# Two query tiles moved into the fills of attention, and two output-projection weight loads queued later

**Profiler page.** One profiled execution on the slowest core, in us unless ns is written; L12 is line 12 of the kernel. 1 busy time (PEld: TensorE's weight loads), 2 busy tenths in 40 slices (PEclk: granted clock), 3 DMA queues, 4 the chain that ended last, 5 costly groups with the idle time before them and its releaser, 6 DMA issues.

```text
span 1995.3 us, 38657 instructions; the slowest of 8 cores (1983.4 to 1995.3 us)
## 1 busy us (share of the span) xinstructions
PE 1918.0 (96%) x13456; PEld 897.9 (45%) x13456; DVE 1267.6 (64%) x2081; ACT 1098.8 (55%) x1243; POOL 171.1 (9%) x265
## 2 busy tenths in 40 slices
PE   5999899999999999999999999999999999999998
PEld 3544444444444445444444444444444444444443
DVE  5623566666666667666666666666666565768677
ACT  2325789888888873544444444444444362526250
POOL 2001111110000100000010000000101000001010
PEclk8999999999999999999999999999999999999999
DMA  9627633332225427788878767766668587678966
GB/s 238 191 43 125 114 68 73 75 81 50 49 65 92 111 66 229 154 157 156 149 148 150 143 133 134 138 127 127 127 129 135 138 295 236 185 226 250 279 205 223
DMA packets 83178, 290.19 MB, mean 145 GB/s; under 512 B 11056, under 2 KB 11056, under 8 KB 69040
## 3 DMA queue, kind: packets, MB, share of 16 engines
q0 software_dynamic: 22080, 148.91, 41.0%
q1 hardware_dynamic: 60912, 138.81, 21.1%
HBM read 394.64 MB, written 60.82 MB: 228 GB/s over the span
## 4 chain that ended last, share of the span: by engine, by line
PE 90%; DVE 4%; DMA 3%; issue 2%; ACT 0%; DVEq 0%; ACTq 0%; POOLq 0%; SPq 0%
PE PS_B L743 14%; PE PS_C L743 14%; PE PS_A L743 11%; PE PS_D L601 6%; PE PS_B L835 5%; PE PS_C L835 5%; PE PS_D L543 5%; PE PS_D L835 4%; PE PS_A L835 4%; PE PS_D L632 3%; PE PS_D L613 3%; PE PS_B L535 3%; PE PS_A L522 3%; DMA arena<-wq 2%; PE PS_B L582 2%
## 5 line engine op out<-in xcount | busy, mean ns | idle before, releaser
L743 PE MATMUL PS_B<-arena 128*128 128x512 bf16 x1280 | 303.9, 380 | 0.3 <-DVE arena L1225 0.3
L743 PE MATMUL PS_C<-arena 128*128 128x512 bf16 x1280 | 291.9, 379 | 0.0
L989 ACT ACTIVATE arena<-arena 128x1024 bf16<-128x1024 bf16 x160 | 161.4, 1051 | 206.1 <-PE PS_C L835 98.4
L916 ACT ACTIVATE arena<-arena 128x1024 bf16<-128x1024 bf16 x256 | 254.7, 1046 | 0.0
L743 PE MATMUL PS_A<-arena 128*128 128x512 bf16 x1024 | 231.8, 379 | 1.0 <-DVE arena L1255 1.0
L1182 DVE TENSOR_TENSOR arena<-arena 128x1024 bf16<-128x1024 bf16 x320 | 215.5, 682 | 2.2 <-ACT arena L916 2.2
L743 PEld LDWEIGHTS PS_B<-arena 128*128 128x128 bf16 x1280 | 125.5, 98 | 152.2 <-issue 2.1
L743 PEld LDWEIGHTS PS_C<-arena 128*128 128x128 bf16 x1280 | 125.2, 98 | 151.0
L902 ACT ACTIVATE arena<-PS_B 128x1024 bf16<-128x1024 f32 x171 | 174.7, 1021 | 30.5 <-PE PS_B L582 28.0
L902 ACT ACTIVATE arena<-PS_A 128x1024 bf16<-128x1024 f32 x171 | 174.6, 1021 | 29.8 <-PE PS_A L582 26.8
L902 ACT ACTIVATE arena<-PS_C 128x1024 bf16<-128x1024 f32 x170 | 173.7, 1022 | 26.2 <-PE PS_C L582 22.7
(11 more groups left out here) (136 smaller groups left out, 2304.5 us busy)
## 6 DMA issues: line engine op xcount, KB each, us to landing
arena<-dws SPq DMA_DIRECT2D x288, 256.0 KB, 4.8
arena<-gwt POOLq DMA_DIRECT2D x32, 1024.0 KB, 8.8
arena<-uwt POOLq DMA_DIRECT2D x32, 1024.0 KB, 8.8
dws<-dwt POOLq DMA_DIRECT2D x64, 512.0 KB, 10.9
arena<-xt SPq DMA_DIRECT2D x16, 1024.0 KB, 12.3
arena<-wq POOLq DMA_DIRECT2D x32, 512.0 KB, 5.6
arena<-wo POOLq DMA_DIRECT2D x6, 2048.0 KB, 23.7
arena<-xt SPq DMA_DIRECT2D x32, 256.0 KB, 4.4
```

Of the source, the lines that this page charges most:

```text
L743: m = e.matmul(BK(bank), w[:, c * P:(c + 1) * P], factor_x(j, c), start=(first and c == 0), stop=(c == 7), skip_group_check=not first)
L916: e.activation(v, v, AF.Copy, bias=-128.0, scale=1.0).then_inc(a_cen, 1)
L989: e.activation(dst, RG(ring_of(g, qt)), AF.Copy, bias=c, scale=1.0).then_inc(a_dcen, 1)
```

**Starting point.**

| what | value |
|---|---|
| time, median of 3 runs (lowest to highest) | 1995.53 us (1992.5 to 1995.69) |
| profiled execution: its time / span of its slowest core, core 4 | 1996.89 / 1995.3 us |
| spans of cores 0 to 7 | 1991.6, 1985.4, 1988.4, 1993.9, 1995.3, 1987.0, 1992.6, 1983.4 us |
| busy share of the span on core 4: TensorE, VectorE, ScalarE | 96%, 64%, 55% |
| TensorE share of the chain that ended last | 90% |
| load of an output-projection weight, 2048 KB, issue to landing: whole run / 100 to 260 us | 23.7 / 35.2 us median |
| load of a query weight, 512 KB: whole run / 100 to 260 us | 5.6 / 11.8 us median |

**Task.**

```python
x = x + attn(layernorm(x))      # x is 4 x 2048 x 2048
x = x + ffn(layernorm(x))
# attn: 32 heads of 64, 8 key-value heads
q = h @ Wq + bq;  k = h @ Wk + bk;  v = h @ Wv + bv
ctx = softmax(q @ k.T / sqrt(64)) @ v
attn = ctx @ Wo + bo
# ffn: W = (integer weights - 128) * scale per row
ffn = (silu(h @ Wg.T) * (h @ Wu.T)) @ Wd.T
```

**Patch.** Query tiles 2 and 3 become the first two fills; 22 query tiles instead of 20 are now shared over steps 1 to 127. The first two output-projection weights are queued at the end of the fills of query tiles 9 and 15. The first query weights wait for eight key tiles instead of nine. The waits follow: the first fill waits for the last transposed tile, and the first context matmul no longer waits for query tile 3.

```diff
-        FILL = [("Q", k) for k in range(4, 24)]
+        FILL = [("Q", k) for k in range(2, 24)]
...
-        for i_ in range(20):
-            share[i_] = list(range(4 + i_ * 124 // 20, 4 + (i_ + 1) * 124 // 20))
+        for i_ in range(22):
+            share[i_] = list(range(1 + i_ * 127 // 22, 1 + (i_ + 1) * 127 // 22))
         for i_ in range(24):
-            share[20 + i_] = ...
+            share[22 + i_] = ...
...  # context(n), TensorE
-                elif st == 0:
-                    e.wait_ge(v_q, 4)
...  # fill_bank_free(f), TensorE
                 if f == 0:
-                    e.wait_ge(v_q, 4)
+                    e.wait_ge(a_tr, 32)
...  # TensorE, step k of 258
-                if k == 0:
-                    queries(2, half(PS_D, 0), 0, 16)
-                    queries(3, half(PS_D, 1), 0, 16)
...  # VectorE, step k
-                if k == 0:
-                    evict_queries(2, half(PS_D, 0))
-                    evict_queries(3, half(PS_D, 1))
...  # GpSimd's DMA queue
-            e.wait_ge(p_k, 9)
+            e.wait_ge(p_k, 8)
             for k in range(4):
                 load_wq(k)
             for k in range(2):
                 e.wait_ge(p_q, k + 1)
                 load_wq(k + 4)
-            load_wo(0, 0, 98)
-            load_wo(1, 1, 114)
             for k in range(258):
-                if k == 0:
-                    for t in (2, 3):
-                        e.wait_ge(p_q, t + 1)
-                        load_wq(t + 4)
...
                 t = fill_ends(k, "Q")
                 if t is not None and t + 4 < 32:
                     e.wait_ge(p_q, t + 1)
                     load_wq(t + 4)
+                if t == 9:
+                    load_wo(0, 0, 98)
+                if t == 15:
+                    load_wo(1, 1, 114)
```

More of the change, by code:

```diff
@@ L337, in build_program @@
         share = {}
-        for i_ in range(20):
-            share[i_] = list(range(4 + i_ * 124 // 20, 4 + (i_ + 1) * 124 // 20))
+        for i_ in range(22):
+            share[i_] = list(range(1 + i_ * 127 // 22, 1 + (i_ + 1) * 127 // 22))
         for i_ in range(24):
-            share[20 + i_] = list(range(128 + i_ * 128 // 24, 128 + (i_ + 1) * 128 // 24))
+            share[22 + i_] = list(range(128 + i_ * 128 // 24, 128 + (i_ + 1) * 128 // 24))
         def ctx_steps(k):
```

**Effect.** Run time stayed within half a per cent, down by 0.18%.

The changed kernel takes 1992.16 us (median of 17 runs) against 1995.94 us for the kernel before beside it: a ratio of 0.9982, with a 95% interval of 0.9974 to 0.9989, or 3.6 us faster by that ratio. The forecast was 1988 us, a gain of 7.5 us; half of it came.

What follows compares the result with a forecast made beforehand. TensorE, over 90% busy, sets the pace in attention's first half; 8 us for stall and clock plus 1 us for tiles gives 9 us on core 4, about 7.5 us showing: 1988 us, range 1983 to 1993.

Steps and rivals of the forecast that it cites:

- Where the time went: Core 4, first half of attention: 6.1 us lost waiting for a query weight, perhaps 2 us more to the clock.
- No new stall: Large loads each follow a query weight; next weight wanted about 50 us later, against 35 us for such a load.
- What the moved tiles are worth: Query tiles 2 and 3 made as fills instead of a block: about 1 us gained on every core.
- The block of 32 matmuls: Query tiles 2 and 3: their 8.69 us block goes, the same matmuls come back as fills at about 7 us.
- the 0.83 us wait for an exponential: TensorE's wait after the block of query tiles 2 and 3: 0.83 us, forecast to go with the block.
- The added waits for the fill bank: Tiles 2 and 3 as fills: two more waits of 0.7 us each, from 6.5 us over 9 times.
- From cores to the metric: Slowest core at about 1986 to 1989 us after taking lost time from each span; about 7.5 us of gain shows.

**Why the prediction was right in direction and wrong by half in size.**

The main cause of the gain: before the change, query weight 6 stood behind two output-projection loads of 2048 KB in GpSimd's DMA queue. On core 4 it landed 40.6 us after its issue, and TensorE stood for it:

```profile
212.99 1.87 PE L543 MATMUL PS_D<-arena 128*128 128x512 bf16 x4 [6.14 <-DMA arena<-wq]
```

Seven of eight cores waited for that weight, 2.2 to 6.1 us, and the mean core 3.5 us. With those loads queued later and nothing else changed, no core waited, and the kernel took 1991.38 us against 1998.16 us, a ratio of 0.9968 (0.9954 to 0.9982). With them only swapped behind query weights 6 and 7, and bytes moving as densely, weight 6 landed after 9.3 us, and the ratio was 0.9973 (0.9962 to 0.9983). The whole change on the same chip gives less, 0.9985 (0.9975 to 0.9995). These intervals overlap, but the mean span of a core says the same: 1987.1 us with the late loads alone, 1989.2 us with the whole change. Its other part costs some of the gain.

The measured 1992.16 us lies near the upper end of the forecast's range of 1983 to 1993 us, and the gain of 0.18% is under the 0.2% to which the forecast gave a chance of 0.74. The direction was forecast for the right reason; that the time stays inside the range is owed to the range's width, since two steps of the sum were wrong.

- **Where the time went: right.** The forecast put the loss at a wait of 6.1 us for a weight behind two large loads, and some 2 us more for the lower clock after it. With the loads late alone, the stage from the first score matmul to the first projection fill fell on core 4 from 315.3 us to 307.9 us: 7.4 us, where 8 us were forecast.
- **No new stall: right.** The forecast saw room for the large loads where they now stand. In the changed kernel they landed in a median of 21.6 us on core 1, the query weights there in 6.7 us, and TensorE waited for neither on any core.
- **What the moved tiles are worth: wrong in sign.** Forecast: 1 us gained on every core by making tiles 2 and 3 as fills. Measured, with the large loads late: at full clock the stage takes 305.9 to 306.4 us with the tiles in step 0 and 307.3 to 307.5 us with both as fills, 1.2 to 1.3 us lost (307.4 less 306.15, the middles of the two ranges). Two terms failed. The block of 32 matmuls was priced at the 8.69 us that it took on core 4, but that core's granted clock was 0.91 in those 20 us; on core 5 of the same kernel, at full clock, it takes 7.08 us, and the forecast itself gave the same matmuls about 7 us as fills. And the 0.83 us wait for an exponential behind the block was counted as saved. But the block hid another one: without it TensorE waits 0.8 us for an exponential ahead of the fourth score block, so that of these waits, 1.1 us in all before, 0.3 us are saved. The added waits for the fill bank were sized rightly, 1.4 us (16.2 against 14.8 us). So the term loses nearly all of its gain and keeps its price. With one tile left in step 0 no wait for an exponential was there at all, and the stage at full clock took 304.5 to 304.9 us.
- **The two parts do not add.** With tiles 2 and 3 moved and the large loads left where they were, no core waited either, because the tile that needs the late weight then starts eight steps later; the ratio was 0.9979 (0.9969 to 0.9989). The forecast put that gain down to the late loads, and did not see that either part would do.
- **From cores to the metric: too low.** Taking each core's lost time from its span, the forecast left a slowest core of 1986 to 1989 us, and read 1988 us as the time. In the 15 executions of the changed kernel that enter its ratio the eight cores averaged 1987.6 us, but the slowest of them 1990.0 us, and which core that was changed from one execution to the next. The time is longer than that span again, by 1.5 to 2.8 us: 1992.74 against 1991.0 us in the profiled execution, as 1996.89 against 1995.3 us before had shown.

**What to carry to other kernels.**

A transfer that is due soon belongs ahead of a large one that is due late, on the same queue; look in the waits of every core for one long wait on a small load, and in the issues for what stands before it. Before a block of work is spread into the gaps of a loop, look at what it covers where it stands, and price it at the clock that it would have elsewhere. When a change has two parts that may remove the same wait, run each alone: here either removed it, the later loads alone gave all of the gain, and the moved tiles took some of it back.

**What was not expected of the hardware.**

TensorE's granted clock fell after the idle at the start of attention on some cores and not on others that had done the same. TensorE on core 1 and then on core 3 after the change (start, length, idle before):

```profile
165.73 0.40 PE L582 MATMUL PS_A<-arena 64*128 64x256 bf16 x4 [0.83 <-ACT arena L897]
166.06 1.52 PE L543 MATMUL PS_D<-arena 128*128 128x512 bf16 x4
```

```profile
165.81 0.40 PE L582 MATMUL PS_A<-arena 64*128 64x256 bf16 x4 [0.83 <-ACT arena L897]
166.13 1.04 PE L543 MATMUL PS_D<-arena 128*128 128x512 bf16 x4
```

Both had stood for about 2 us and then for 0.83 us; four query matmuls then take 1.52 us on core 1 and 1.04 us on core 3. Between 160 and 180 us the mean granted clock was 0.91 on core 1 and 1.00 on core 3, that is, part of the stretch was spent at 1.2 instead of 2.4 GHz. Over the whole change's two traces the stage took 307.3 to 307.5 us on the six cores at 1.00, 308.2 to 309.3 us on the seven at 0.91 and 309.6 to 310.0 us on the three at 0.83. So this chance alone moves a core by up to 2.7 us, beside a gain of 3.6 us, and which cores it meets changes from trace to trace. Why it meets some cores and not others stays open; so does why 22 fills waited less for their bank than 21.

TensorE also stood in the middle of a group of context matmuls, where nothing that the profile shows held it. Core 3 with the order of the loads swapped:

```profile
187.40 0.52 PE L601 MATMUL PS_D<-arena 128*64 128x256 bf16 x6
190.18 0.30 PE L601 MATMUL PS_D<-arena 128*64 128x256 bf16 x2 [2.26 <-issue]
```

Such a stretch, 0.9 to 2.3 us at 186 to 190 us, is on three cores of this kernel and on three of the kernel before; with one tile moved it is on six cores, 0.5 to 2.7 us at 272 to 275 us. A large load was in flight each time, and no run shows one of 0.5 us or more in that place otherwise. On the core above, one packet of the instruction queue falls between 187 and 190 us, while the packets of the queue that carries the weights take 95.6% of the 16 engines' time. That TensorE waited for its instructions there is not shown.
